# Weight sums in halves, early steps in another order, and turned integers of the feed-forward made 16 bits wide by GpSimd

## The chip, the cores and the metric

One core of a Trainium2 chip runs the whole kernel. The metric is the device time of one execution in microseconds (us). The engines are TensorE (PE in the rows; PEld is its loading of weights), VectorE (DVE), ScalarE (ACT), GpSimd (POOL) and SyncE (SP, which only issues transfers). Each engine takes its own instructions in their written order and waits on semaphores.

## What is computed

```python
x = x + cross_attention(layernorm(x), ctx)     # 32 batches, 100 queries, 361 keys (16 of them "dca" keys), 512 wide, 16 heads
x = x + ffn(layernorm(x))

def _weight_quant(w):
    scale = 1.0 / jnp.clip(jnp.mean(jnp.abs(w)), EPS)
    return jnp.clip(jnp.round(w * scale), -1, 1) / scale
def _act_quant(x):
    scale = 127.0 / jnp.clip(jnp.max(jnp.abs(x), axis=-1, keepdims=True), EPS)
    return jnp.clip(jnp.round(x * scale), -128, 127) / scale
gate = silu(bitlinear(x, w1)); up = bitlinear(x, w2)      # 512 -> 1408
return bitlinear(gate * up, w3)                           # 1408 -> 512
```

`bitlinear` is an RMS norm, the rounding of each row to integers up to 127, the rounding of the weights to -1, 0, 1, and a product. Keys and queries are normalised per head, as the rows are. The last 16 context rows of each batch (dca) are a second, small attention with weights of its own, whose result is added.

## The kernel before, in words

**Beginning (0 to about 81 us).** Weights come in by SP. DVE takes means out of them, ACT writes a rounded "high" part, DVE the "low" rest (`high_w`, `low_w`), since the attention's products are made of three products of such parts. The dca keys and values of all batches are made here (`project_dca_k`, `norm_dca`, `turn_dca`, `affine_dca`, `low_dca`, `copy_dca_v`) and stored to DRAM.

**Attention (to about 980 us).** Every engine has a function `body(b)`, which is written out for every batch b; in it stand steps of batches b-2 to b+2, so that the batches overlap. PE's order is projections of keys, values and queries, scores, turns of the softmax's result (`turn_p`) and the products with the values. ACT makes the exponentials (`softmax`) and copies the turned pieces (`copy_pt`); GpSimd makes the roots (`k_norm`, `q_norm`) and the low parts; DVE the row maxima, biases and variances. PE has one bank PT for turned pieces, so the next turn waits for ACT's copy. PE's turn of the dca weights (`turn_d`, L829) waits for ACT's `affine_k` (L1168), whose bank it takes.

**The feed-forward's weights.** Inside the attention ACT sums the weights' absolute values in 12 pieces of 1408 columns (`sum_piece`, L1084), six in each of batches 1 and 2, in groups of 2, 1, 2 and 1 (`SUMMED`), each loaded by ACT itself into one of two buffers RW. PE adds the sums in batch 3 (`WEIGHED`). Then 48 chunks of 352 columns are rounded by ACT (L1093), clipped by DVE (L1637) and made ternary by ACT (L1099), two chunks for each of batches 5 to 28 (`TERNARY`).

**Feed-forward (from about 980 us).** 25 tiles of 128 rows, `tbody(t)` on each engine. PE: `ups` (24 products into Z), `turn_t` of the next tile (4 turns, L985), `turn_h` of the tile before (11 turns, L1015), `down` of the tile before (11 products, L1026). Rounded values are held as float plus a large constant MAGIC, so the fraction is gone; PE turns them as 32-bit floats, and ACT's copy out of the bank (`copy_t` L1354, `h_copy` L1384) takes MAGIC off and writes bf16. ACT's order in a tile is `swish` of part 0, `round_z` of the tile before (1408 columns in one instruction, L1367), `swish` 1, `copy_t`, two `h_copy`, `square_z` 0, `swish` 2, `square_z` 1, the third `h_copy`, `square_t`, `square_z` 2. Sixteen of the tiles run in a hardware loop (`tsteps`), the rest are written out.

In the rows SG is what `swish` writes, WS the gated product (`hidden`, L1845), ZQ the rounded one, TZ the rounded input row, XQT and HQT the turned bf16 operands, and fs the small factors of each row.

Of the kernel before, what the change touches and what calls it, by code (L numbers as in the profile page):

```python
# [63 lines left out]
def build(nc, x, yT, ydT, wq, wk, wv, wkd, wvd, wo, bq, bk, bv, bkd, bvd, bo,  # L64
# [5 lines left out]
    with ExitStack() as ctx:  # L70
# [324 lines left out]
        def _(sp):  # L395
# [31 lines left out]

            def load_chunks(b):

                for q in pieces(TERNARY, b)[1::2]:  # L430
                    n, c = divmod(q, CHUNKS // 3)
                    sp.wait_ge(f_abs, 12)
                    sp.wait_ge(f_loaded[q % 2], 16 * (6 + q // 2))
                    need(sp, f_quant, q - 3)
                    sp.dma_start(chunk_place(q), raw[n][:, c * CHUNK:c * CHUNK + CHUNK]).then_inc(f_loaded[q % 2], 16)
# [1516 lines left out]
```

## Time and profile before

| | |
|---|---|
| median of 3 runs | 1223.16 us (1221.94 to 1223.54) |
| the profiled execution | 1221.55 us, of which its span is 1219.7 us |
| PE busy | 1150.0 us, 94% of the span, 10276 instructions |
| DVE busy | 985.8 us, 81% |
| ACT busy | 944.6 us, 77% |
| POOL busy | 742.2 us, 61% |

The busy share is a mean over stages with different limits, and a PE that reads busy need not be at its peak. "Granted clock" is the share of full speed that TensorE had: 1.00 is 2.4 GHz, 0.50 is 1.2 GHz, and what lies between is a mixture over the stretch.

### The profile page before, as it was taken

The numbers are of one execution on the slowest core, as the hardware profiler recorded it, in microseconds if no ns is written. First come the engines' busy times: TensorE is split into PE (matmuls) and PEld (weight loads), VectorE is DVE, ScalarE is ACT, GpSimd is POOL, SyncE is SP. The second block draws the span as 40 slices with busy tenths as digits, with TensorE's granted clock in tenths as the row PEclk, the third lists the DMA queues.
The fourth block names the chain that finished last, engine by engine and source line by source line (L and its number), as shares of the span: only waits on it lengthen the run. The fifth ranks groups of instructions, "written<-read, shape, count | busy, mean of one in ns | idle before, by whom it ended". The sixth has DMA issues, their size and how long they took to land.

```text
span 1219.7 us, 28942 instructions
## 1 busy us (share of the span) xinstructions
PE 1150.0 (94%) x10276; PEld 827.7 (68%) x10276; DVE 985.8 (81%) x2065; ACT 944.6 (77%) x2418; POOL 742.2 (61%) x518
## 2 busy tenths in 40 slices
PE   6588879999999999999999999999999799999997
PEld 2256657777777777777777777777776555555554
DVE  6967657888888898888888898888886568888885
ACT  2538787788888887888888887888887668888885
POOL 2486657777777787777777787777775122222221
PEclk9889889999999999999999999999999799999999
DMA  7033331221111212221111112221100101121110
GB/s 230 35 106 119 101 107 42 51 55 37 38 46 46 50 46 54 56 50 37 37 46 46 48 48 54 58 48 38 37 19 17 66 23 52 54 69 52 66 46 35
DMA packets 81437, 69.12 MB, mean 57 GB/s; under 512 B 48280, under 2 KB 62616, under 8 KB 81304
## 3 DMA queue, kind: packets, MB, share of 16 engines
q1 hardware_dynamic: 78520, 57.67, 17.3%
q10 hardware_dynamic: 2784, 9.71, 2.6%
q8 instruction: 80, 1.31, 0.5%
q14 instruction: 53, 0.43, 0.1%
HBM read 51.09 MB, written 16.25 MB: 55 GB/s over the span
## 4 chain that ended last, share of the span: by engine, by line
PE 83%; ACT 8%; DVE 3%; issue 2%; POOL 2%; DMA 1%; ACTq 0%; SPq 0%; DVEq 0%; POOLq 0%
PE PJ L669 31%; PE PT L806 12%; PE Z L1002 10%; PE Z L796 6%; PE CTX L821 6%; PE PJ L1026 5%; ACT Pb L1186 3%; PE CTX L839 3%; PE PJ L753 2%; PE PT L1015 2%; ACT PTs L1200 1%; POOL kr L529 1%; ACT RW L1084 1%; PE PJ L718 1%; PE CTX L1015 1%
## 5 line engine op out<-in xcount | busy, mean ns | idle before, releaser
L529 POOL TENSOR_TENSOR kr<-kvar,half 128x16 f32<-128x16 f32 (+1 forms) x96 | 318.6, 3319 | 74.1 <-DVE kvar L1537 66.7
L1186 ACT ACTIVATE Pb<-Z,nmax 100x345 f32<-100x345 f32 x512 | 279.3, 563 | 25.9 <-DVE SD L1565 22.8
L1570 DVE TENSOR_REDUCE nmax<-Z 100x2 f32<-100x690 f32 x256 | 221.5, 868 | 41.2 <-PE Z L796 41.2
L1200 ACT ACTIVATE PTs<-PT 128x400 f32<-128x400 f32 (+1 forms) x384 | 195.0, 508 | 65.7 <-PE PT L806 63.6
L806 PE MATMUL PT<-ident,Pb 100*128 100x100 f32 (+1 forms) x1536 | 208.2, 259 | 18.4 <-ACT PTs L1200 16.4
L806 PEld LDWEIGHTS PT<-ident,Pb 100*128 100x128 f32 (+1 forms) x1536 | 165.7, 149 | 74.0 <-issue 38.5
L1002 PE MATMUL Z<-W,XQT 128*128 128x512 fp8e4 (+1 forms) x600 | 127.4, 362 | 0.2 <-DVE WS L1845 0.2
L1186 ACT ACTIVATION_READ_ACCUMULATOR Pb<-Z,nmax 100x1 f32 x512 | 113.0, 221 | 0.0
L529 POOL TENSOR_TENSOR qr<-qvar,half 125x16 f32<-125x16 f32 x26 | 76.7, 2948 | 41.4 <-DVE qvar L1519 41.3
L1002 PEld LDWEIGHTS Z<-W,XQT 128*128 128x128 bf16 x600 | 58.5, 98 | 57.8 <-issue 1.7
L821 PE MATMUL CTX<-PTs,V 128*32 128x100 f32 (+1 forms) x3072 | 95.1, 257 | 0.0
L526 POOL TENSOR_TENSOR KT1low<-KF,KT1high 128x512 fp32r<-128x512 f32 (+1 forms) x48 | 58.4, 1216 | 57.8 <-DVE KT1high L1552 57.8
L526 POOL TENSOR_TENSOR KT0low<-KF,KT0high 128x512 fp32r<-128x512 f32 (+1 forms) x48 | 58.7, 1223 | 53.9 <-DVE KT0high L1552 53.9
L1530 DVE TENSOR_TENSOR Kb<-PJ,Bk 128x512 f32<-128x512 f32 (+1 forms) x96 | 65.7, 684 | 24.7 <-PE PJ L669 11.4
L627 POOL TENSOR_TENSOR fs<-fs,ones_half 128x2 f32<-128x2 f32 (+1 forms) x27 | 18.4, 681 | 106.2 <-DVE fs L1798 106.2
L821 PEld LDWEIGHTS CTX<-PTs,V 128*32 128x32 f32 (+1 forms) x3072 | 66.1, 112 | 24.1 <-issue 18.6
L529 POOL TENSOR_TENSOR fs<-fs,half 128x1 f32<-128x1 f32 (+1 forms) x52 | 32.2, 619 | 69.5 <-DVE fs L1821 69.5
L1168 ACT ACTIVATE KF<-PJ,norm 128x512 f32<-128x512 f32 (+1 forms) x96 | 72.2, 752 | 0.9 <-ACT RW L1084 0.9
L1155 ACT ACTIVATE Ksq<-Kb 128x512 f32<-128x512 f32 (+1 forms) x96 | 60.8, 634 | 11.6 <-DVE Kb L1530 11.6
L1026 PE MATMUL PJ<-W,HQT 128*128 128x512 fp8e4 x275 | 68.4, 383 | 0.0
L1845 DVE SCALAR_TENSOR_TENSOR WS<-Z,fs,SG 128x512 f32<-128x512 f32 (+1 forms) x75 | 52.6, 702 | 19.0 <-ACT SG L1375 18.2
L1542 DVE TENSOR_TENSOR Kb<-Kb,kr 128x512 f32<-128x512 f32 (+1 forms) x96 | 65.5, 682 | 1.0 <-POOL kr L529 1.0
(224 smaller groups left out, 3038.4 us busy)
## 6 DMA issues: line engine op xcount, KB each, us to landing
Yf<-yT SPq DMA_DIRECT2D x32, 361.0 KB, 3.5
XC<-x_scratch SPq DMA_DIRECT2D x25, 256.0 KB, 2.7
out<-OUT SPq DMA_DIRECT2D x25, 256.0 KB, 2.0
Xb<-x SPq DMA_DIRECT2D x25, 250.0 KB
x_scratch<-X SPq DMA_DIRECT2D x25, 250.0 KB
VB<-vd_scratch SPq DMA_DIRECT2D x256, 4.0 KB, 2.0
RW<-w1r ACTq DMA_DIRECT2D x4, 704.0 KB, 4.6
RW<-w2r ACTq DMA_DIRECT2D x4, 704.0 KB, 4.1
```

Of the source, the lines that this page charges most:

```text
L526: pool.tensor_tensor(dst, full, high.bitcast(F32), ALU.subtract).then_inc(ready, 1)
L529: pool.tensor_tensor(dst, src, half[0:rows, 0:n], ALU.pow).then_inc(ready, 1)
L669: mm = pe.matmul(out_, l, r, start=n == 0, stop=n == len(terms) - 1)
L796: mm = pe.matmul(S[j][0:S1, 0:SW], QT[i][r, g, S1 * (b[1] % 5):S1 * (b[1] % 5) + S1], KT[p][m][r, g, :], start=n == 0, stop=n == 2)
L806: mm = pe.transpose(PT[0:ROWS[c], j * S1:j * S1 + S1], Pb[0:S1, g % 2, j, c * P:c * P + ROWS[c]], ident[0:S1, 0:S1])
L821: mm = pe.matmul(CTX[HD * j:HD * j + HD, g * S1:g * S1 + S1], V[b[1] % 2][0:K, c, HD * h:HD * h + HD], PTs[CH * (g % 2) + c][0:K, j * S1:j ...
L1002: mm = pe.matmul(bank_[:, 0:NCOL[n]], XQT[t[1] % 2][:, c * P:c * P + P], W12[w][:, c * HID + NOFF[n]:c * HID + NOFF[n] + NCOL[n]], start=c ...
L1026: mm = pe.matmul(YB[:, :], HQT[:, k * P:k * P + P], W3[:, k * QD:k * QD + QD], start=k == 0, stop=k == HC - 1)
L1168: act.activation(KF[(b[1] + c) % 2][:, :, 0:R], src, ACT.Identity, bias=KB_, scale=KW).then_inc(kt_full, 1)
L1186: act.activation(Pb[0:S1, g % 2, j, :], S[j][0:S1, 0:MAIN], ACT.Exp, bias=nmax[:, h:h + 1], accum_out=rsum[b[1] % 2][:, h:h + 1]).then_inc ...
L1200: act.activation(PTs[CH * (g % 2) + c][0:ROWS[c], :], PT[0:ROWS[c], 0:GROUP * S1], ACT.Copy).then_inc(pt_copied, 1)
L1570: dve.tensor_reduce(nmax[:, h:h + 2], Z[0:S1, 2 * i:2 * i + 2, 0:MAIN], X, ALU.max, negate=True).then_inc(s_max, 1)
```

## The change

Four things are done together.

1. *Sums.* The 12 pieces become 24 halves of 704 columns. The first six are loaded by SP at the start, into the places of the later ternary weights (`RAW`), and are summed by ACT in the body before batch 0; the other 18 are loaded by SP and summed one after softmax 3 and one after softmax 11 of batches 0 to 8. PE adds them up in batch 9. The chunks follow in batches 11 to 22 (two each) and 23 to 30 (three each).
2. *Order of the beginning.* Of the dca steps, `norm_dca` and `turn_dca` go one body later, three of four `copy_dca_v` earlier, `affine_dca` later, `low_dca` behind `q_norm`; `low_w` of Wo goes earlier and the folding of the value bias later on DVE and PE.
3. *Turns.* GpSimd takes MAGIC off and writes 16-bit integers (bf16) into new tiles TI and ZI; PE turns these as an ordinary bf16 product with a bf16 identity `unit`; ACT's copies only copy. `round_z` becomes three instructions (512, 512, 384 columns).
4. *Loop.* The tiles in the hardware loop are written out.

```diff
+HALVES = 24
+EARLY = 6
-            with eng.Fori(0, (NT - 9) // 8) as i:
-                for k in range(8):
-                    body((i, 5 + k), True, True, True)
+            for k in range(1, NT - 4):
+                body((0, k), True, True, True)
-        SUMS = {1: range(0, 6), 2: range(6, 12)}
-        WEIGHED = (0, 3)
-        TERNARY = {5 + k: (None, 2 * k, None, 2 * k + 1) for k in range(CHUNKS // 2)}
+        SUMS = {k: (EARLY + 2 * k, None, EARLY + 2 * k + 1, None) for k in range((HALVES - EARLY) // 2)}
+        WEIGHED = (0, 9)
+        TERNARY = {11 + k: (None, 2 * k, None, 2 * k + 1) for k in range(12)}
+        TERNARY.update({23 + k: (None, 24 + 3 * k, 25 + 3 * k, 26 + 3 * k) for k in range(8)})
...
+            def sum_half(h):
+                act.wait_ge(f_loaded[h % 2], loads(h))
+                act.activation(half_place(h), half_place(h), ACT.Abs, accum_out=wabs[:, h:h + 1]).then_inc(f_abs, 1)
...
+            def whole_t(t):
+                pool.wait_ge(t_quant, tnum(t) + 1)
+                need(pool, t_turned, tnum(t))
+                pool.tensor_scalar(TI[:, :], TZ, MAGIC, None, ALU.subtract).then_inc(t_whole, 1)
+            def whole_z(t, n):
+                r = slice(NOFF[n], NOFF[n] + NCOL[n])
+                pool.wait_ge(z_rounded, 3 * tnum(t) + n + 1)
+                need(pool, h_turned, 3 * tnum(t) + n - 2)
+                pool.tensor_scalar(ZI[:, r], ZQ[:, t[1] % 2, r], MAGIC, None, ALU.subtract).then_inc(z_whole, 1)
             def tbody(t, loads, prepares, projects):
                 back(shift(t, 1))
+                if not final(t):
+                    whole_t(shift(t, 1))
+                if projects:
+                    for n in range(3):
+                        whole_z(shift(t, -1), n)
                 if prepares:
                     t_rsqrt(shift(t, 2))
                 roots(shift(t, 2))
...
-                pe.wait_ge(t_quant, tnum(t) + 1)
+                pe.wait_ge(t_whole, tnum(t) + 1)
-                    mm = pe.transpose(turned_bank(t)[:, c * P:c * P + P], TZ[:, c * P:c * P + P], ident[:, :])
+                    mm = pe.matmul(turned_bank(t)[:, c * P:c * P + P], TI[:, c * P:c * P + P], unit[:, :], start=True, stop=True)
...
+                pe.wait_ge(z_whole, 3 * T + n + 1)
-                    mm = pe.transpose(TB[n % 2][:, c * P:c * P + P], ZQ[:, t[1] % 2, k * P:k * P + P], ident[:, :])
+                    mm = pe.matmul(TB[n % 2][:, c * P:c * P + P], ZI[:, k * P:k * P + P], unit[:, :], start=True, stop=True)
...
-                act.activation(ZQ[:, k % 2, :], WS[:, k % 2, :], ACT.Copy, bias=MAGIC, scale=z_factor(t, QUANT)).then_inc(z_rounded, 1)
+                for n in range(3):
+                    r = slice(NOFF[n], NOFF[n] + NCOL[n])
+                    act.activation(ZQ[:, k % 2, r], WS[:, k % 2, r], ACT.Copy, bias=MAGIC, scale=z_factor(t, QUANT)).then_inc(z_rounded, 1)
...
                     if at(b, -1):
                         square_dca(2)
+                        copy_dca_v(0)
+                        for h in range(EARLY):
+                            sum_half(h)
+                        copy_dca_v(1)
                         high_w(Wq, wqf, wq_centred, 2, wq_high)
                         square_dca(3)
-                        copy_dca_v(0)
+                        copy_dca_v(2)
                         rsqrt_dca()
```

GpSimd's order in the beginning, before the change; kr, qr and xr are roots, KDTlow the low parts of the dca keys, Y1low that of batch 1's context, KT0low that of batch 0's keys:

```order
L529 TENSOR_TENSOR kr<-kvar,half 89x16
L526 TENSOR_TENSOR KDTlow<-Yd,KDThigh 128x4x128 x2
L526 TENSOR_TENSOR Y1low<-Yf,Y1high 128x722
L526 TENSOR_TENSOR KT0low<-KF,KT0high 128x4x128
L529 TENSOR_TENSOR qr<-qvar,half 125x16
L526 TENSOR_TENSOR KDTlow<-Yd,KDThigh 128x4x128 x2
L526 TENSOR_TENSOR KT0low<-KF,KT0high 128x4x128
```

And after it:

```order
L563 TENSOR_TENSOR kr<-kvar,half 89x16
L560 TENSOR_TENSOR Y1low<-Yf,Y1high 128x722
L560 TENSOR_TENSOR KT0low<-KF,KT0high 128x4x128
L563 TENSOR_TENSOR qr<-qvar,half 125x16
L560 TENSOR_TENSOR KDTlow<-Yd,KDThigh 128x4x128 x4
L560 TENSOR_TENSOR KT0low<-KF,KT0high 128x4x128
```

Two low parts of dca keys no longer stand ahead of Y1low.

ACT's order where the first sums of batch 1 stood (Pb an exponential, KF the keys with weight and bias, PTs a turned piece), before:

```order
L1186 ACTIVATE Pb,rsum<-Z,nmax 100x345
L1084 ACTIVATE RW,wabs<-RW 128x1408
L1080 DMA RW<-w1r 128x1408
L1084 ACTIVATE RW,wabs<-RW 128x1408
L1080 DMA RW<-w1r 128x1408
L1168 ACTIVATE KF<-PJ,norm 128x512
L1200 ACTIVATE PTs<-PT 89x400
L1205 ACTIVATE PdT<-PJ 128x200
```

And after:

```order
L1229 ACTIVATE Pb,rsum<-Z,nmax 100x345
L1131 ACTIVATE RW,wabs<-RW 128x704
L1211 ACTIVATE KF<-PJ,norm 128x512
L1243 ACTIVATE PTs<-PT 89x400
L1248 ACTIVATE PdT<-PJ 128x200
```

One sum of half the width stands ahead of KF in place of two whole ones and two transfers.

ACT's order in a tile of the feed-forward, before:

```order
L1375 ACTIVATE SG<-Z,fs 128x512
L1366 REGISTER_ALU
L1367 ACTIVATE ZQ<-WS,fs 128x1408
L1371 REGISTER_ALU
L1375 ACTIVATE SG<-Z,fs 128x512
L1354 ACTIVATE XQT<-PJ 128x512
L1384 ACTIVATE HQT<-PT 128x512
L1384 ACTIVATE HQT<-CTX 128x512
```

And after:

```order
L1416 ACTIVATE SG<-Z,fs 128x512
L1408 ACTIVATE ZQ<-WS,fs 128x512 x2
L1408 ACTIVATE ZQ<-WS,fs 128x384
L1416 ACTIVATE SG<-Z,fs 128x512
L1393 ACTIVATE XQT<-PJ 128x512
L1425 ACTIVATE HQT<-PT 128x512
L1425 ACTIVATE HQT<-CTX 128x512
```

The rounding is three rows in a line, and nothing else has moved.

## Rows read from the trace of the kernel before

**Rows 1.** The page's part on the chain that ended last, shares by engine.
```profile
PE 83%; ACT 8%; DVE 3%; issue 2%; POOL 2%; DMA 1%; ACTq 0%; SPq 0%; DVEq 0%; POOLq 0%
```

**Rows 2.** Busy time in stretches: length, PE, PEld, DVE, ACT, POOL, granted clock, DMA.
```profile
120.00:125.00 5.00, 5.00 (x38) 3.73 (x37) 2.88 (x5) 2.68 (x9) 2.12 (x2) 0.50 0.28 113
129.99:167.49 37.50, 29.07 (x273) 21.82 (x271) 21.57 (x47) 29.36 (x72) 22.06 (x12) 0.91 0.44 130
167.49:197.72 30.23, 27.10 (x277) 20.91 (x275) 20.03 (x42) 25.57 (x66) 17.10 (x10) 0.94 0.23 69
282.65:308.68 26.03, 25.42 (x273) 19.54 (x272) 23.68 (x49) 22.43 (x63) 21.82 (x13) 1.00 0.18 43
1012.90:1193.14 180.24, 179.65 (x1001) 101.39 (x1000) 153.21 (x381) 151.13 (x321) 46.92 (x101) 1.00 0.18 57
```

**Rows 3.** Waits, 90 to 200 us: us in total, times, longest.
```profile
PE PT L806 <- ACT PTs L1200: 8.8, 6, 3.5
PE PJ L829 <- ACT KF L1168: 6.4, 2, 3.2
```

**Rows 4.** Timeline at batch 1's first sums: start, duration, instruction, [idle before <- releaser].
```profile
116.04 1.38 ACT L1084 ACTIVATE RW<-RW 128x1408 f32<-128x1408 f32 x1 [0.41 <-ACT RW L1084]
118.81 0.41 PE L829 MATMUL PJ<-ident,DE 100*128 100x100 f32 x2 [3.19 <-ACT KF L1168]
```

**Rows 5.** Timeline of an undisturbed batch, the same two steps.
```profile
411.30 0.80 ACT L1168 ACTIVATE KF<-PJ,norm 128x512 f32<-128x512 f32 x1
412.32 0.39 PE L829 MATMUL PJ<-ident,DE 100*128 100x100 f32 x2
```

**Rows 6.** The beginning, timeline, PE and POOL.
```profile
60.56 0.77 PE L669 MATMUL PJ<-Wkhigh,Y1high 128*128 128x512 f32 x1 [6.62 <-POOL Y1low L526]
76.16 0.31 POOL L617 MEMSET KT1high<- 128x4 f32 x1 [3.79 <-DVE Wolow L1447]
```

**Rows 7.** The feed-forward's ring, timeline of one tile, all engines.
```profile
1061.94 0.60 ACT L1375 ACTIVATE SG<-Z,fs 128x384 f32<-128x384 f32 x1
1062.64 0.62 DVE L1845 SCALAR_TENSOR_TENSOR WS<-Z,fs,SG 128x384 f32<-128x384 f32 x1 [0.69 <-ACT SG L1375]
1063.74 0.63 ACT L1348 ACTIVATE Tsq<-TN 128x512 f32<-128x512 f32 x1 [0.15 <-DVE TN L1826]
1065.08 0.16 DVE L1796 TENSOR_REDUCE fs<-zsum 128x1 f32<-128x3 f32 x1 [0.25 <-ACT Zsq L1360]
1065.52 0.70 POOL L627 TENSOR_TENSOR fs<-fs,ones_half 128x2 f32<-128x2 f32 x1 [3.53 <-DVE fs L1798]
1066.96 1.47 ACT L1367 ACTIVATE ZQ<-WS,fs 128x1408 f32<-128x1408 f32 x1 [0.72 <-DVE fs L1809]
1066.96 0.49 DVE L1837 TENSOR_SCALAR TZ<-TN,fs 128x512 f32<-128x512 f32 x1
1067.33 0.20 POOL L638 TENSOR_TENSOR fs<-fs 128x4 f32<-128x4 f32 x1 [0.17 <-POOL fs L631]
1068.34 0.67 ACT L1375 ACTIVATE SG<-Z,fs 128x512 f32<-128x512 f32 x1
1068.49 0.42 PEld L1015 LDWEIGHTS PT<-ident,ZQ 128*128 128x128 f32 x4 [0.26 <-ACT ZQ L1367]
1069.86 0.61 ACT L1384 ACTIVATE HQT<-CTX 128x512 bf16<-128x512 f32 x1
1070.95 0.60 ACT L1375 ACTIVATE SG<-Z,fs 128x384 f32<-128x384 f32 x1
```

**Rows 8.** ACT's rounding of a 352-column chunk: ns min/median/max, first and last start.
```profile
L1093 ACT ACTIVATE RW<-RW,wscale x48: 586/589/649, 251.6 to 891.9; 128x352 f32<-128x352 f32 x48
```

**Rows 9.** GpSimd's instructions by form: busy us, mean ns | idle before.
```profile
L519 POOL MEMSET VB<- 128x512 f32 x2 | 1.0, 524 | 0.0
L513 POOL TENSOR_SCALAR_AFFINE_SELECT ident<-ident 128x128 f32<-128x128 f32 x1 | 0.3, 292 | 0.2 <-POOL ident L511 0.2
L526 POOL TENSOR_TENSOR KT0low<-KF,KT0high 128x512 fp32r<-128x512 f32 x32 | 38.7, 1210 | 40.4 <-DVE KT0high L1552 40.4
```

More of the change, by code:

```diff
@@ L238, in build @@
             sem(n) for n in ("mean_done", "root_done", "rms_done", "rms_weighed", "factored", "back_done", "z_rounded"))
-        t_bn, t_mv, t_var, t_rstd, t_normed, t_squared, t_largest, t_quant, t_turned, t_ready = (
-            sem("t_" + n) for n in ("bn", "mv", "var", "rstd", "normed", "squared", "largest", "quant", "turned", "ready"))
+        t_bn, t_mv, t_var, t_rstd, t_normed, t_squared, t_largest, t_quant, t_whole, t_turned, t_ready = (
+            sem("t_" + n) for n in ("bn", "mv", "var", "rstd", "normed", "squared", "largest", "quant", "whole", "turned", "ready"))
         gate_done, up_done, swish_done, z_done = (sem(n) for n in ("gate_done", "up_done", "swish_done", "z_done"))
@@ L426, in load_dca, with load_half @@
                                      :, :, u, :]).then_inc(vd_loaded[p], 16)
-            def load_chunks(b):
[L430 to L435, printed above, removed]
+            def load_half(h):
+                m, k = divmod(h, 2)
+                n, c = divmod(m, 4)
+                if h >= EARLY:
+                    sp.wait_ge(f_loaded[h % 2], loads(h) - 16)
+                    need(sp, f_abs, h - 3)
+                sp.dma_start(half_place(h), raw[n][:, c * HID + k * (HID // 2):c * HID + (k + 1) * (HID // 2)]).then_inc(f_loaded[h % 2], 16)
+            def load_chunks(b):
+                for q in pieces(TERNARY, b):
+                    if q is not None:
+                        n, c = divmod(q, CHUNKS // 3)
+                        sp.wait_ge(f_abs, HALVES)
+                        sp.wait_ge(f_loaded[q % 2], 16 * (HALVES // 2 + q // 2))
+                        need(sp, f_quant, q - 3)
+                        sp.dma_start(chunk_place(q), raw[n][:, c * CHUNK:c * CHUNK + CHUNK]).then_inc(f_loaded[q % 2], 16)
             def store_x1(t):
@@ L458, in _ @@
             load_dca((0, 0))
+            for h in pieces(SUMS, (0, 0)):
+                if h is not None:
+                    load_half(h)
             sp.wait_ge(o_ready, 1)
@@ L470, in body @@
                     store_x1(out_tile(prev2))
+                for h in pieces(SUMS, next1):
+                    if h is not None:
+                        load_half(h)
                 load_chunks(next1)
@@ L602, in body @@
                     if at(b, -1):
-                        low_dca(2)
-                        low_dca(3)
+                        for t in range(DT):
+                            low_dca(t)
                 if live(next1):
@@ L879, in body @@
                             project_dca_k(t)
+                    if at(b, -1):
+                        for t in range(DT):
+                            turn_dca(t)
                 if live(prev):
@@ L949, in body @@
                             project_dca_v(t)
-                        for t in range(DT):
-                            turn_dca(t)
                 if live(b):
@@ L1246, in body @@
                     if at(b, 0):
[L1247 to L1248 removed]
+                        copy_dca_v(3)
                 if live(prev2):
@@ L1353, in copy_t @@
                 need(act, up_done, 3 * (T - 1))
-                act.activation(XQT[k], turned_bank(t)[:, :], ACT.Copy, bias=-MAGIC).then_inc(t_ready, 1)
+                act.activation(XQT[k], turned_bank(t)[:, :], ACT.Copy).then_inc(t_ready, 1)
             def square_z(t, n):
@@ L1383, in h_copy @@
                 w = TURN[n] * P
-                act.activation(HQT[:, 4 * n * P:4 * n * P + w], TB[n % 2][:, 0:w], ACT.Copy, bias=-MAGIC).then_inc(h_ready, 1)
+                act.activation(HQT[:, 4 * n * P:4 * n * P + w], TB[n % 2][:, 0:w], ACT.Copy).then_inc(h_ready, 1)
             def tbody(t, loads, prepares, projects):
@@ L1676, in body @@
                     var_q(tile(next1))
+                    if at(b, -1):
+                        refine_dca()
+                        for t in range(DT):
+                            norm_dca(t)
                 if live(prev):
@@ L1695, in body @@
                         var_dca(0)
+                    if at(b, -1):
+                        low_w(Wo, wof, wo_high, o_ready)
                 if live(b):
```

112 lines of the change are left out of this document (50 added, 62 removed).

## The prediction

> **What bounds the kernel now.** I read the busy time by stretches first, then the waits of the stretch that stands out, then the chain, and last one tile of the feed-forward in order of time. The stretches' edges are ACT's copies of the finished context, one for each batch. Batches 1 and 2 take 37.50 and 30.23 us with PE busy for 29.07 and 27.10 and a granted clock of 0.91 and 0.94; a later batch of the same place in the pattern takes 26.03 us at 1.00 [rows 2]. So the attention is PE's once it runs, and its first batches are not. There PE waits 8.8 us for ACT's copies and 6.4 us for ACT's `affine_k` [rows 3], and the timeline shows what ACT does meanwhile: whole weight sums of 1.38 us with 0.41 us between them, after which PE starts its turn 3.19 us late [rows 4].
>
> The chain that ended last gives PE 83% [rows 1], and in the feed-forward PE is busy for 179.65 of 180.24 us [rows 2]. That reads as PE-bound, but the tile says otherwise. ACT's SG of part 2 starts at 1061.94 and again at 1070.95, a tile of 9.01 us. From it go WS on DVE (which had waited for SG), the normalised row, Tsq on ACT (which had waited for it), the last square, DVE's sum (which had waited for ACT), the root on POOL (which had waited for DVE), and DVE's factors, for which ACT's ZQ had waited 0.72 us. From ZQ at 1066.96 ACT runs without an idle moment through SG, XQT, two HQT and a square to the next SG at 1070.95, 3.99 us [rows 7]. That is a closed ring of ACT, DVE and POOL, and PE has no link in it. PE's loading of the turned weights in fact waits 0.26 us for ZQ [rows 7]. PE is just as long as the ring, not the ring.
>
> **The sums.** Batches 1 and 2 have 37.50 + 30.23 us against about 26.05 us each without sums (26.03 for batch 1's place [rows 2]; I take the same for batch 2): 15.6 us too much. The first stall of 3.19 us lies before that, in batch 0's second half, and the 5 us after it run at a clock of 0.50, so 2.5 us more are lost there [rows 2, 4]; with 0.8 for the smaller waits of rows 3 I take 6.5 us. Removed by taking the sums apart: 22.1 us. If other waits stood behind them it would be less; I bound it by 15 and 24.
>
> What the halves cost: 704 columns. From 352 columns in 0.589 us [rows 8] and 1408 in 1.47 [rows 7], a column costs 0.83 ns and an instruction 0.30 us; since the next instruction starts about 0.09 us before the end (ZQ 1.47, SG after 1.38 [rows 7]), 0.20 us of that counts in a row of instructions. A half is 0.59 + 0.20 us, less than two whole sums (2.8 us and two gaps of 0.41) by 2.8 us. Two sums made PE 3.19 us late, so some 0.6 us of ACT's delay is free there. In a quiet batch KF ends at 412.10 and PE's turn starts at 412.32, 0.2 us of slack with a chunk's step already ahead of it [rows 5]. So a half at that place costs 0.1 to 0.2 us of PE, twice in each of nine batches: +2 us (0 to 4). The six early halves, 4.8 us, stand in ACT's wait for the centred query weights; I count them at nothing. If their 2.2 MB of transfers delay one of the loads behind which the beginning stands, this cover is gone, for up to 4 us.
>
> The chunks of batches 23 to 30 come three to a batch, so at two places ACT has a rounding and a ternary step in a row (0.9 us) where one stood: by the same slack about 0.2 us of PE each, 16 times: +3 us (0 to 6).
>
> **The beginning.** PE's projection for batch 1 waits 6.62 us for Y1low, ahead of which POOL makes two KDTlow (1.2 us each by the same form in rows 9); they go behind it: 2.4 us. POOL then stands 3.79 us until Wolow is ready [rows 6], before the low part that batch 0's scores need; `low_w` of Wo now runs earlier, so this wait goes. The two add to 6.2 us if nothing comes late after them. Late next are POOL's four KDTlow in a row behind `q_norm` (5 us of POOL before the next low part of keys) and `norm_dca` on DVE, so I take 5 us (0 to 8). The value bias's folding moves out of the way at no cost, since its reader is batch 0's context.
>
> **The feed-forward.** PE's 15 turns of a tile get cheaper. PE isn't in the ring, so this is worth nothing. What is in the ring is ZQ in three instructions: two more at 0.20 us, +0.4 us in each of 22 full tiles, and 0.5 us for the last ones: +9 us (7 to 10). The copies lose their bias, which no row prices; I take 0 (a gain of 0.05 us each, four to a tile, would give back 5 us at most). Written-out tiles against the hardware loop: tiles of both kinds would have to differ in rows 7's period; I take 0.
>
> GpSimd is new in the path. After L638 ends at 1067.53 (TZ is done at 1067.45) it makes TI, ZI 0, ZI 1 and ZI 2 [rows 7]. With w for 512 columns, ZI 1 is ready at 1067.53 + 3w, four turns and the handoffs add about 0.4 (PE's loads take 0.42 for four now), and ACT wants the second HQT at 1069.86 + 0.4 = 1070.26. So POOL is hidden while w is below 0.78 us, and above it each 0.1 us costs 0.3 us a tile. Behind it on POOL stands the root of the next row, wanted after 1070.4. No row has this operation. A memory fill of 512 columns takes 0.524 us, below which a read and a write can't come, and the subtraction of two tiles 1.21 us [rows 9]. The nearest row is the one-input select over 128 columns, 0.292 us [rows 9]: if it too has some 0.83 ns to a column (an estimate, the fill's 0.524 us over 512 columns less a fixed part of 0.1), 512 columns are 0.61 us; if its excess grows with the width, 0.75. I take 0.68: hidden. For the share of w above 0.78 I add 1 us.
>
> By the Trainium skill, GPSIMD Engine Reference, section Engine selection, one-input work there is roughly at line rate, and section Elementwise — side-by-side cycle accounting puts a body with few operations at about one cycle of 1.2 GHz an element, which by itself makes 0.44 us an estimate for 512. The same table sends elementwise work to VectorE and gives 2.6 cycles an element for two inputs, by which 512 would take 1.1 us; the two-input row, 1.21 us [rows 9], agrees with that.
>
> **The sum.** -15.6 - 6.5 + 2 + 3 - 5 + 9 + 1 = -12.1 us. The profiled execution took 1221.55 us, so 1209.5; the median of the runs stands 1.6 us above it, which makes **1211 us**.
>
> **The rivals.**
> *PE bounds the feed-forward.* For it: the chain and 99.7% busy. Against: the ring without a gap, and PE's load waiting for ZQ. Then the +9 goes, and 15 turns at half of about 0.105 us (0.42 for four [rows 7]) save 0.8 us a tile, 20 us in all: 1211 - 29 = 1182.
> *GpSimd becomes the bound (the other side).* If a one-input instruction costs what the two-input one does, 1.21 us, the second HQT can start at 1067.53 + 3.63 + 0.4 = 1071.56, 1.3 us late, in a ring that has to wait for it each tile: +31 us over 24 tiles, 1241. It decides the sign from w = 0.96 us, where 24 tiles lose 13 us. For it: the subtraction of two tiles in rows 9. Against: the fill and the select. The skill's table of engines, just cited, is this rival's rule if its two-input figure held for all elementwise work.
> *The early gain fails.* The beginning finds another wait of the same length, and batch 0 stays slow: 5 + 6.5 us less, 1222 or 1223, about no change. For it: a beginning that hangs on many short waits. Against: both removed waits are on PE's or POOL's own path.
> *The change doesn't do what it says*, since the stalls in batches 1 and 2 are the transfers' (DMA share 0.44 in batch 1 [rows 2]) and not the sums': 1211 + 15.6 = 1227. Against: ACT, not a transfer, is what PE waited for.
>
> **How the numbers follow.** The forecast has 0.58 (its own range 1203 to 1219), PE as the bound 0.10, GpSimd 0.15, the failed early gain 0.12, the last 0.05. The range of 1196 to 1228 leaves out most of the first rival and of the second. A measurement tells apart about 0.2%, 2.4 us. Faster is the forecast, the first rival, most of the third and the mild cases of GpSimd: 0.79; the same 0.05; slower 0.16.
>
> **What would show it.** Right: batches 1 and 2 at 26 to 27 us with the clock at 1.00; the first scores at 76 us or so in place of 81; ACT's ZQ 9.4 us apart with PE idle 1 us of it; POOL's TENSOR_SCALAR of 512 columns below 0.78 us. Wrong: tiles of 9.0 us or less (the ring wasn't the bound, or two ACT instructions more cost nothing), tiles above 9.8 with ACT's HQT waiting for PE and PE for POOL (the second rival), a PE clock below 1.00 in the feed-forward, or ACT's sums still followed by idle PE.

## The result, and the profile after

The kernel after takes **1301.93 us** (median of 4 runs, 1301.18 to 1302.24) against 1223.15 before (1221.94 to 1223.54). The ratio is 1.0645, with a 95% interval of 1.0627 to 1.0663: slower by 79 us, where I had forecast 1211 us and a range up to 1228. The profiled execution has a span of 1300.4 us against 1219.7.

The page's share of the chain that ended last, of the kernel after, by engine; PE had 83% before [rows 1]:

```profile
PE 59%; ACT 16%; POOL 10%; issue 8%; DVE 4%; DMA 1%; SPq 0%; POOLq 0%; DVEq 0%; ACTq 0%
```

Busy time in stretches of the kernel after (length, PE, PEld, DVE, ACT, POOL, granted clock, DMA share, GB/s). Rows 1, 2 and 3 are the stretch after the first stall, batch 1 and batch 2, and row 4 is the feed-forward, at the same times as in rows 2:

```profile
120.00:125.00 5.00, 5.00 (x56) 3.97 (x57) 4.72 (x9) 4.52 (x14) 3.37 (x3) 1.00 0.02 5
126.48:153.14 26.66, 25.44 (x273) 19.49 (x272) 23.15 (x47) 22.59 (x63) 22.34 (x13) 1.00 0.18 46
153.14:179.67 26.53, 25.83 (x277) 20.00 (x276) 21.37 (x42) 22.59 (x62) 18.89 (x12) 1.00 0.22 56
1012.90:1193.14 180.24, 139.43 (x728) 65.49 (x726) 112.23 (x278) 119.00 (x261) 113.73 (x131) 0.91 0.14 44
```

Batches 1 and 2 went from 37.50 and 30.23 us [rows 2] to 26.66 and 26.53, at a full clock: that part came as forecast. The feed-forward is another matter. POOL, busy for 46.92 us of this stretch before, is busy for 113.73; PE fell from 179.65 to 139.43, and its clock from 1.00 to 0.91. (The stretch holds 20 tiles before and 14 to 15 after, which is why PE's busy time falls.)

The starts of ACT's copies of the finished context (one a batch) and of ZQ (one a tile) split the loss between the two profiled executions. The last context copy comes at 974.11 us, 7.6 earlier than before (981.72). From it to the first ZQ it takes 17.2 us in place of 12.65; from the first ZQ to the last 297.2 in place of 215.0; and behind the last 1.5 us more. -7.6 + 4.6 + 82.2 + 1.5 = +80.7, the difference of the spans. So the loss is behind the attention. All but a few us of it is between the ZQ of the 25 tiles, most of which stand 11.58, 12.88 or 13.08 us apart where they stood 9.01 apart.

The new GpSimd instructions by form, whole kernel (count, busy us, mean ns, idle before), answering the price that rows 9 were to bound:

```profile
L683 POOL TENSOR_SCALAR ZI<-ZQ 128x512 bf16<-128x512 f32 x50 | 73.7, 1491 | 1.1 <-ACT ZQ L1408 1.1
L677 POOL TENSOR_SCALAR TI<-TZ 128x512 bf16<-128x512 f32 x25 | 37.4, 1498 | 1.9 <-DVE TZ L1878 1.3
L683 POOL TENSOR_SCALAR ZI<-ZQ 128x384 bf16<-128x384 f32 x25 | 29.3, 1171 | 0.0
```

One subtraction of a constant over 512 columns takes 1.49 us, not 0.68. It is dearer than the two-input row of 1.21 us [rows 9], which I had taken for the upper bound. Three of the waits of the kernel after from 1000 to 1290 us (total, times, longest):

```profile
ACT HQT L1425 <- PE PT L1067: 44.6, 39, 1.7
PE CTX L1067 <- POOL ZI L683: 24.4, 23, 1.1
PE PT L1067 <- POOL ZI L683: 23.7, 23, 1.1
```

None of these was among the long waits before. One tile of the kernel after in order of time, to be read against rows 7 (start, duration, instruction, [idle before <- releaser]):

```profile
1129.67 1.84 ACT L1408 ACTIVATE ZQ<-WS,fs 128x512 f32<-128x512 f32 x3 [0.53 <-DVE fs L1850]
1130.25 1.50 POOL L677 TENSOR_SCALAR TI<-TZ 128x512 bf16<-128x512 f32 x1
1131.71 4.08 POOL L683 TENSOR_SCALAR ZI<-ZQ 128x512 bf16<-128x512 f32 x3
1131.80 0.40 PE L1037 MATMUL PJ<-unit,TI 128*128 128x128 bf16 x4 [0.80 <-POOL TI L677]
1133.26 0.40 PE L1067 MATMUL PT<-unit,ZI 128*128 128x128 bf16 x4 [1.06 <-POOL ZI L683]
1134.72 0.40 PE L1067 MATMUL CTX<-unit,ZI 128*128 128x128 bf16 x4 [1.06 <-POOL ZI L683]
1135.15 0.60 ACT L1425 ACTIVATE HQT<-CTX 128x512 bf16<-128x512 f32 x1 [0.86 <-PE CTX L1067]
1136.66 1.91 PE L1078 MATMUL PJ<-W,HQT 128*128 128x512 fp8e4 x4
1138.93 0.49 ACT L1425 ACTIVATE HQT<-PT 128x384 bf16<-128x384 f32 x1 [1.49 <-PE PT L1067]
1142.55 1.84 ACT L1408 ACTIVATE ZQ<-WS,fs 128x512 f32<-128x512 f32 x3 [0.32 <-DVE fs L1850]
```

TI, ZI 0 and ZI 1 follow each other on POOL without a gap, and each of PE's three turns waits for one of them, four short products after each 1.5 us. The second HQT starts 5.48 us after ZQ; before it was 2.90 (1069.86 less 1066.96) [rows 7]. Then comes a second thing: the four PJ products from 1136.66 take 1.91 us. In the next tile the same four take 1.03, and there the third HQT doesn't wait for PE. The granted clock in stretches of these two tiles (columns as above):

```profile
1131.00:1135.00 4.00, 1.08 (x14) 0.74 (x14) 2.69 (x6) 2.28 (x5) 4.00 (x4) 1.00 0.10 37
1136.00:1139.00 3.00, 3.00 (x11) 1.35 (x10) 2.07 (x5) 1.51 (x6) 0.34 (x1) 0.50 0.00 0
1143.00:1148.00 5.00, 2.29 (x20) 1.10 (x18) 3.57 (x8) 3.15 (x6) 4.97 (x5) 1.00 0.34 98
1148.00:1154.00 6.00, 6.00 (x33) 2.95 (x32) 3.62 (x11) 4.70 (x12) 2.53 (x4) 1.00 0.01 3
```

In the first tile PE is busy 1.08 us of 4 while it waits for POOL, and then works 3 us at 0.50, the lower of its levels (1.2 GHz); that tile is 12.88 us. In the second PE waits 0.59, 1.06 and 1.06 us for TI and the two parts of ZI (0.80, 1.06 and 1.06 in the first), no fall follows, and the tile is 11.58 us. So there were two theories to test for the size: GpSimd's duration in the ring, and a clock that falls after the gaps which it opens.

### The profile page after: what moved, and what is told of

Same layout as the page of the kernel before. It is cut to its first block, busy times and chain, and to the rows that moved or that the text cites. A ratio compares the mean times of both kernels' runs of the same rounds, so it can differ in the third digit from the quotient of the medians.

```text
span 1300.4 us, 28828 instructions
## 1 busy us (share of the span) xinstructions
PE 1164.6 (90%) x10276; PEld 812.5 (62%) x10276; DVE 985.7 (76%) x2066; ACT 963.4 (74%) x2492; POOL 885.5 (68%) x618
## 3 DMA queue, kind: packets, MB, share of 16 engines
q10 hardware_dynamic: 1056, 1.06, 0.3%
## 4 chain that ended last, share of the span: by engine, by line
PE 59%; ACT 16%; POOL 10%; issue 8%; DVE 4%; DMA 1%; SPq 0%; POOLq 0%; DVEq 0%; ACTq 0%
PE PJ L720 27%; PE PT L857 9%; ACT Pb L1229 6%; POOL ZI L683 5%; PE Z L847 5%; PE CTX L872 5%; PE Z L1054 3%; ACT PTs L1243 3%; PE CTX L890 3%; PE PJ L1078 2%; PE PJ L804 1%; ACT Zsq L1399 1%; POOL fs L658 1%; ACT KF L1211 1%; ACT Tsq L1387 1%
## 5 line engine op out<-in xcount | busy, mean ns | idle before, releaser
L1054 PE MATMUL Z<-W,XQT 128*128 128x512 fp8e4 (+1 forms) x600 | 142.6, 393 | 0.0
L683 POOL TENSOR_SCALAR ZI<-ZQ 128x512 bf16<-128x512 f32 (+1 forms) x75 | 102.1, 1384 | 1.1 <-ACT ZQ L1408 1.1
L1054 PEld LDWEIGHTS Z<-W,XQT 128*128 128x128 bf16 x600 | 61.2, 104 | 63.4 <-issue 10.8
L1078 PE MATMUL PJ<-W,HQT 128*128 128x512 fp8e4 x275 | 82.0, 440 | 0.0
```

The source lines that it names most:

```text
L683: pool.tensor_scalar(ZI[:, r], ZQ[:, t[1] % 2, r], MAGIC, None, ALU.subtract).then_inc(z_whole, 1)
L1054: mm = pe.matmul(bank_[:, 0:NCOL[n]], XQT[t[1] % 2][:, c * P:c * P + P], W12[w][:, c * HID + NOFF[n]:c * HID + NOFF[n] + NCOL[n]], start=c ...
L1078: mm = pe.matmul(YB[:, :], HQT[:, k * P:k * P + P], W3[:, k * QD:k * QD + QD], start=k == 0, stop=k == HC - 1)
```

## The experiments

**The attention's part alone.** The feed-forward is that of the kernel before:

```diff
-                if not final(t):
-                    whole_t(shift(t, 1))
-                if projects:
-                    for n in range(3):
-                        whole_z(shift(t, -1), n)
...
-    mm = pe.matmul(TB[n % 2][:, c * P:c * P + P], ZI[:, k * P:k * P + P], unit[:, :], start=True, stop=True)
+    mm = pe.transpose(TB[n % 2][:, c * P:c * P + P], ZQ[:, t[1] % 2, k * P:k * P + P], ident[:, :])
```

> The kernel after with the feed-forward of the kernel before (the turns by transposes of TZ and ZQ, ZQ rounded in one instruction, the loop kept); the sums in halves, the reordered first steps and the chunks stay. Theory A (the parts add up): in the two traces CT copies leave the attention 7.6 us earlier after the change, and everything lost is behind the last CT copy, so this kernel takes 1223.2 - 7.6 = 1215.6 us (1213 to 1218), its feed-forward tiles at 9.0 us each. Theory B (the attention part hands its gain back to the feed-forward, by its data or its place): 1221 to 1225. Theory C (the sums and chunks themselves slow the feed-forward): above 1225.

Measured: 1214.55 us (1213.07 to 1215.73), before 1222.73 beside it, ratio 0.9929 (0.9912 to 0.9946); tiles of 9.01 us. Theory A. The sums and the order are a gain of 8 us by themselves, and nothing of the loss is theirs.

**The turns alone.** The kernel before with `whole_t` and `whole_z`, PE's products on TI and ZI, the rounding in three and the tiles written out:

```diff
+                if not final(t):
+                    whole_t(shift(t, 1))
+                if projects:
+                    for n in range(3):
+                        whole_z(shift(t, -1), n)
...
-    mm = pe.transpose(TB[n % 2][:, c * P:c * P + P], ZQ[:, t[1] % 2, k * P:k * P + P], ident[:, :])
+    mm = pe.matmul(TB[n % 2][:, c * P:c * P + P], ZI[:, k * P:k * P + P], unit[:, :], start=True, stop=True)
```

> The kernel before with the feed-forward's turns made by GpSimd (TI and ZI as 16-bit integers, ZQ rounded in three) and the feed-forward's loop written out, as the change has it; sums and first steps as before. Theory A (the parts add up; all the loss is in the feed-forward): after 1301.9 less the attention part, which measured 1214.55 - 1222.7 = -8.2 by itself, gives 1310 us (1307 to 1313). Theory B (part of the loss needs the sums in halves beside it, for instance where chunks are made just ahead of the first tiles): below 1305.

Measured: 1310.49 us (1310.07 to 1311.59), ratio 1.0714 (1.0694 to 1.0734). Theory A: the two parts add. -8.2 and +87.9 make +79.7, and the change has +78.8. The same kernel with its hardware loop kept gave no time, so writing the loop out has no run of its own. But a tile is 9.38 us in the loop of the next experiment and 9.38 written out in the kernel with the copy, further down, so in a tile it is worth nothing.

**The rounding in three alone:**

```diff
-    act.activation(ZQ[:, k % 2, :], WS[:, k % 2, :], ACT.Copy, bias=MAGIC, scale=z_factor(t, QUANT)).then_inc(z_rounded, 1)
+    for n in range(3):
+        r = slice(NOFF[n], NOFF[n] + NCOL[n])
+        act.activation(ZQ[:, k % 2, r], WS[:, k % 2, r], ACT.Copy, bias=MAGIC, scale=z_factor(t, QUANT)).then_inc(z_rounded, 1)
...
-    pe.wait_ge(z_rounded, T + 1)
+    pe.wait_ge(z_rounded, 3 * T + 3)
```

> The kernel before with ZQ rounded in three instructions (512, 512 and 384 columns) instead of one; PE waits for all three as it waited for the one. The prediction's term: the ring of a tile has ACT in it and grows by 0.4 us, +9 us in 25 tiles, 1232 us (1230 to 1236). In the trace after, the three take 0.71 + 0.71 + 0.60 = 2.02 us where the one took 1.47: if ACT's time is wholly in the ring, +0.55 x 25 = +13.8, 1237. Rival (PE bounds the tile, busy 199.4 of 200 us there, and ACT has slack): 1223 to 1225.

Measured: 1231.88 us (1231.02 to 1232.37), ratio 1.0074 (1.0057 to 1.0090): +9.2 us. Two successive ZQ of this kernel in the timeline:

```profile
1041.55 1.84 ACT L1369 ACTIVATE ZQ<-WS,fs 128x512 f32<-128x512 f32 x3 [0.73 <-DVE fs L1811]
1050.93 1.84 ACT L1369 ACTIVATE ZQ<-WS,fs 128x512 f32<-128x512 f32 x3 [0.73 <-DVE fs L1811]
```

They are 9.38 us apart, and the three end 1.84 us after the first starts, where the one took 1.47 [rows 7]. All of these 0.37 us is in the tile, though PE was busy for 179.65 of 180.24 us before [rows 2]. So ACT's rounding is in the ring. By itself this does not take PE out of it, since PE waits for the rounding too. The kernel with the copy, further down, does: its turns on PE are the cheaper ones (PE is busy for 174.76 us from 1000 to 1190, against 182.28 here), and its tile is 9.38 us all the same.

**GpSimd writes 32-bit numbers** (in place, and PE turns them by transposes):

```diff
-    pool.tensor_scalar(ZI[:, r], ZQ[:, t[1] % 2, r], MAGIC, None, ALU.subtract).then_inc(z_whole, 1)
+    pool.tensor_scalar(ZQ[:, t[1] % 2, r], ZQ[:, t[1] % 2, r], MAGIC, None, ALU.subtract).then_inc(z_whole, 1)
```

> The kernel after, but GpSimd writes its result in place as 32-bit numbers and PE turns them by 32-bit transposes (280 ns each against 233 of the 16-bit product in the two traces). Theory A (the cost of 1.49 us is GpSimd's one pass over 512 columns, whatever it writes): the instructions stay within 0.1 us of 1.49, and with PE's longer turns the time is 1302 to 1315 us. Theory B (making 16-bit numbers is the dear part, as the two-input form that writes 32-bit ones takes 1.21 us): they fall to 1.2 us or less, the tile by at least 0.9 us, and the time to 1280 or less.

Measured: 1308.90 us (1306.82 to 1310.56), ratio 1.0703 (1.0685 to 1.0721). GpSimd's instructions by form in its feed-forward:

```profile
L680 POOL TENSOR_SCALAR ZQ<-ZQ 128x512 f32<-128x512 f32 x32 | 47.1, 1489 | 0.0
```

1489 ns against 1491. The narrower output neither costs nor saves anything on GpSimd; theory A.

**The price by itself.** 32 instructions behind GpSimd's last one in the kernel of the first experiment:

```diff
+    one(pool.memset(SA[:, :], 1.0))
+    one(pool.memset(S16[:, :], 1.0))
+    for w in (512, 256, 128):
+        A, B = SA[:, 0:w], S16[:, 0:w]
+        for _ in range(2):
+            one(pool.tensor_scalar(B, A, 1.0, None, ALU.subtract))
+        for _ in range(2):
+            one(pool.tensor_scalar(A, A, 1.0, None, ALU.subtract))
+        for _ in range(2):
+            one(pool.tensor_copy(B, A))
+        for _ in range(2):
+            one(pool.tensor_tensor(B, A, A, ALU.subtract))
+        for _ in range(2):
+            one(pool.tensor_tensor(A, A, A, ALU.subtract))
```

> The kernel of the first experiment with 32 instructions put behind GpSimd's last one, on two tiles of their own, one after the other: tensor_scalar (subtract one constant) and tensor_copy and tensor_tensor, from 32-bit to 16-bit and to 32-bit numbers, of 512, 256 and 128 columns. Only their durations are read. Theory A (GpSimd's pass has its own price per column, whoever works beside it): tensor_scalar of 512 takes 1.49 us here too, and about half at 256. Theory B (in the feed-forward it was slowed by the engines beside it): 1.2 us or less here. The prediction's figure was 0.68 us. For tensor_copy and for the two-input form: as tensor_scalar where the pass over columns is the price; well below 1.49 for the copy where the arithmetic is.

The timeline of GpSimd there; each line holds two instructions, so a duration is to be halved:

```profile
1200.90 0.52 POOL L683 MEMSET SA<- 128x512 f32 x1
...
1202.10 3.07 POOL L688 TENSOR_SCALAR S<-SA 128x512 bf16<-128x512 f32 x2
1205.25 3.06 POOL L690 TENSOR_SCALAR SA<-SA 128x512 f32<-128x512 f32 x2
1208.37 1.28 POOL L692 CAST S<-SA 128x512 bf16<-128x512 f32 x2
1209.74 2.16 POOL L694 TENSOR_TENSOR S<-SA 128x512 bf16<-128x512 f32 x2
...
1214.22 1.78 POOL L688 TENSOR_SCALAR S<-SA 128x256 bf16<-128x256 f32 x2
...
1217.93 0.86 POOL L692 CAST S<-SA 128x256 bf16<-128x256 f32 x2
```

For 512 columns: 1.53 us with a constant, 1.08 with two inputs, 0.64 for a plain copy, 0.52 for a fill. With the feed-forward's other engines idle or at their end the constant form is no cheaper than in the ring, so its neighbours aren't the cause. From 256 to 512 columns it pays 2.5 ns a column ((3.07 - 1.78) / 2 / 256), the copy 0.8. My estimate of 0.68 took the slope of a fill. It would have been right for the copy. The time of this kernel (1228.92 us, one run) has the added instructions at its end and says nothing.

**Another form on GpSimd: a copy.** The number is q + 1.5 x 2^23, whose low 16 bits are q as a signed integer:

```diff
-    pool.tensor_scalar(TI[:, :], TZ, MAGIC, None, ALU.subtract)
+    pool.tensor_copy(TI[:, :], low16(TZ))
...
-    pool.tensor_scalar(ZI[:, r], ZQ[:, t[1] % 2, r], MAGIC, None, ALU.subtract)
+    pool.tensor_copy(ZI[:, r], low16(ZQ[:, t[1] % 2, r]))
+def low16(v): return v.bitcast(mybir.dt.int16).rearrange("p (n two) -> p n two", two=2)[:, :, 0]
```

> The kernel after, but GpSimd makes TI and ZI by a copy in place of a subtraction: it reads the low 16 bits of each 32-bit number as a signed integer (the number is q + 1.5 x 2^23, so these bits are q) and writes it as bf16. The copy of 512 columns took 0.64 us in the measurement before, the subtraction 1.53. Theory A (the prediction's timetable holds and only the price of the instruction was wrong: below 0.78 us GpSimd is hidden and only the rounding in three costs, tiles of 9.4 us, the clock full): attention's 1214.5 + 9 for the rounding + 1, 1225 us (1221 to 1229). Theory B (any hand-over to GpSimd between ACT and PE costs, or reading every second 16-bit number is as dear as the subtraction): 1240 or more.

Measured: 1223.91 us (1220.74 to 1225.39, 10 runs), before 1223.93 beside it, ratio 1.0001 (0.9989 to 1.0012). GpSimd's form, and two successive ZQ in the timeline:

```profile
L686 POOL CAST ZI<-ZQ 128x512 bf16<-128x512 int16 x42 | 24.6, 613 | 0.0
```

```profile
1056.35 1.84 ACT L1411 ACTIVATE ZQ<-WS,fs 128x512 f32<-128x512 f32 x3 [0.90 <-DVE fs L1853]
1065.72 1.84 ACT L1411 ACTIVATE ZQ<-WS,fs 128x512 f32<-128x512 f32 x3 [0.90 <-DVE fs L1853]
```

Another form of GpSimd's instruction takes 78 us off the kernel after. The tile is 9.37 or 9.38 us, the same as with the rounding in three alone: at 0.61 us GpSimd is hidden.

**Between the two: the two-input form**, with a second input of one column read again and again:

```diff
-    pool.tensor_scalar(ZI[:, r], ZQ[:, t[1] % 2, r], MAGIC, None, ALU.subtract)
+    pool.tensor_tensor(ZI[:, r], ZQ[:, t[1] % 2, r], magic[:, :].to_broadcast([P, NCOL[n]]), ALU.subtract)
```

> The kernel after, but GpSimd subtracts the constant in its two-input form, the second input one column that is read again and again (1.08 us for 512 columns with two whole inputs in the measurement before, against 1.53). Theory A (above 0.78 us each 0.1 us costs 0.3 us a tile, as the prediction worked out): tiles of 9.4 + 3 x 0.30 = 10.3 us, 1225 + 24 x 0.9 = 1246 us, up to 15 more where PE's clock falls (1243 to 1261). Theory B (not the duration, but that GpSimd stands between the two engines): as after, 1290 or more.

Measured: 1244.44 us (1243.94 to 1245.53), ratio 1.0176 (1.0158 to 1.0195). By form and in the timeline:

```profile
L684 POOL TENSOR_TENSOR ZI<-ZQ,magic 128x512 bf16<-128x512 f32 x38 | 38.7, 1039 | 0.0
```

```profile
1050.53 1.84 ACT L1409 ACTIVATE ZQ<-WS,fs 128x512 f32<-128x512 f32 x3 [0.71 <-DVE fs L1852]
1060.73 1.84 ACT L1409 ACTIVATE ZQ<-WS,fs 128x512 f32<-128x512 f32 x3 [0.71 <-DVE fs L1852]
```

Tiles of 10.20 us for w = 1.04. With 11.57 for 1.49 (the next experiment, whose clock is full) the slope is 1.37 / 0.45 = 3.0 us of tile per us of w, and the line through these two points meets the 9.38 of a hidden GpSimd at w = 0.77. The prediction had worked out 3 and 0.78.

**The gaps filled.** The kernel after, with products whose results are thrown away:

```diff
+    if n < 2:
+        for _ in range(4):
+            pe.matmul(TB[n][:, :], unit[:, :], W3[:, 0:QD], start=True, stop=True)
     pe.wait_ge(z_whole, 3 * T + n + 1)
```

> The kernel after with 4 products of 512 columns, whose results are thrown away, given to PE ahead of each of its waits for the first and the second third of ZI (8 in a tile). They fill gaps of 0.8 and 1.1 us in which PE only waits. Theory A (the tiles of 12.9 to 13.1 us are those in which PE's granted clock falls after such gaps, and the ring by GpSimd alone is 11.6): the clock is granted in full, all tiles take 11.6 to 11.8 us, 24 x (12.4 - 11.7) = 17 us less, 1285 us (1280 to 1290). Theory B (the clock has no part; GpSimd's chain alone makes the longer tiles): no gain, 1302 us or more, by up to 25 x 0.5 = 12 us for the added work.

Measured: 1277.37 us (1275.19 to 1278.70), 24.6 less than the kernel after, ratio to before 1.0440 (1.0417 to 1.0463). Its feed-forward in a stretch, and the first turn of ZI and the four PJ products in the timeline:

```profile
1000.00:1190.00 190.00, 167.27 (x950) 77.92 (x948) 127.88 (x315) 136.35 (x294) 130.89 (x150) 1.00 0.14 47
```

```profile
1132.69 0.40 PE L1070 MATMUL PT<-unit,ZI 128*128 128x128 bf16 x4 [0.19 <-POOL ZI L683]
1135.68 1.03 PE L1081 MATMUL PJ<-W,HQT 128*128 128x512 fp8e4 x4
```

The clock is 1.00 over the whole stretch, the tiles are 11.57 us (the first ones 11.3), and first to last ZQ takes 274.4 us against 297.2: 22.8 us of the loss was the clock's. PE did more work in each tile, and the kernel got faster. Theory A, with the gain underestimated (I had 17, and a range that ended at 1280 us).

**TI alone on GpSimd.** The kernel before with its tiles written out; ZQ stays in one instruction and is turned as before:

```diff
+                if not final(t):
+                    whole_t(shift(t, 1))
...
-    mm = pe.transpose(turned_bank(t)[:, c * P:c * P + P], TZ[:, c * P:c * P + P], ident[:, :])
+    mm = pe.matmul(turned_bank(t)[:, c * P:c * P + P], TI[:, c * P:c * P + P], unit[:, :], start=True, stop=True)
```

> The kernel before (its loop written out) in which GpSimd makes TI alone, one instruction of 1.49 us in each tile; ZQ is rounded in one and turned as before. Theory A (what costs is where GpSimd's instruction stands: TI is made for the tile after next to GpSimd's idle time of 3.5 us a tile, and hides there; the three of ZI, 4.15 us between ZQ and PE's turns, are the loss): 1223 to 1227 us. Theory B (every microsecond that GpSimd is given in a tile lengthens it, since its roots stand in the ring behind it): 1.5 us x 25, 1250 to 1260.

Measured: 1241.74 us (1240.80 to 1242.90), ratio 1.0152 (1.0132 to 1.0173). Neither theory. Its timeline and its waits from 1000 to 1190 us:

```profile
1047.61 1.47 ACT L1383 ACTIVATE ZQ<-WS,fs 128x1408 f32<-128x1408 f32 x1 [0.65 <-DVE fs L1826]
1057.25 1.47 ACT L1383 ACTIVATE ZQ<-WS,fs 128x1408 f32<-128x1408 f32 x1 [0.64 <-DVE fs L1826]
```

```profile
PE PJ L1001 <- POOL TI L647: 17.5, 19, 1.1
```

9.64 us a tile, +0.63: TI isn't hidden by POOL's idle time, since PE wants it 0.9 us (17.5 / 19) before it is there, and XQT and HQT stand behind that turn on ACT. From the first ZQ to the last it takes 229.1 us in place of 215.0. Most of the rest stands ahead of the first ZQ: from the last context copy to there it takes 17.2 us where it took 12.65, just as in the kernel after. That is the first TI, for which PE waits in both kernels. Of the kernel after:

```profile
979.82 0.61 PE L1037 MATMUL PT<-unit,TI 128*128 128x128 bf16 x4 [3.67 <-POOL TI L677]
```

In the kernel before, PE's wait at this place is 1.23 us and its clock stays at 1.00. In the kernel with TI alone it is 3.66 us, and from 988.5 to 994, behind it, the clock is 0.50. So the 4.6 us that the change loses ahead of its tiles are TI's too, the wait and the clock together.

**Where the sums stand.** Two last kernels on the base of the first experiment. The first spreads the chunks:

```diff
-    WEIGHED = (0, 9)
-    TERNARY = {11 + k: (None, 2 * k, None, 2 * k + 1) for k in range(12)}
-    TERNARY.update({23 + k: (None, 24 + 3 * k, 25 + 3 * k, 26 + 3 * k) for k in range(8)})
+    WEIGHED = (0, 8)
+    TERNARY, q_ = {}, 0
+    for k_ in range(10, 29):
+        n_ = 3 if (k_ - 10) % 2 == 0 else 2
+        TERNARY[k_] = (None, q_, q_ + 1, q_ + 2) if n_ == 3 else (None, q_, None, q_ + 1)
+        q_ += n_
```

> The kernel of the first experiment (attention's part alone, 1214.55 us) with the same chunks in other batches: the scale one batch earlier, two or three chunks in batches 10 to 28 in turn (10 batches with a third one) and none in 29 and 30. In its CT copies batches 23 to 28 with three chunks cost 0.5 us each and 29 to 31, which had none in the kernel before, 3.5 together. Theory A (a third chunk costs 0.5 us in any batch, chunks in the last batches more): 10 x 0.5 = 5 us in place of 6.6, 1213 us. Theory B (a third chunk is free where ACT has slack and dear only near the end): 1208 to 1210. Theory C: no change.

The second moves the halves as well:

```diff
-    SUMS = {k: (EARLY + 2 * k, None, EARLY + 2 * k + 1, None) for k in range((HALVES - EARLY) // 2)}
+    SUMS = {k: (None, EARLY + 2 * k, None, EARLY + 2 * k + 1) for k in range((HALVES - EARLY) // 2)}
```

> The kernel of the run before, and the two halves that ACT sums in batches 0 to 8 moved from the first and third of a batch's four places to the second and fourth, where the chunks stand that cost nothing at two a batch. Theory A (the place of a half decides its cost; it cost 0.7 us a batch in batches 3 to 6): 2 to 4 us less than the run before. Theory B (the halves' added time on ACT is the cost, wherever they stand): no change.

Measured: 1215.67 us (1213.21 to 1216.95) for the first, ratio 0.9941 (0.9928 to 0.9955), which can't be told from the first experiment's 0.9929: its spreading gained nothing that can be measured. The second: **1209.07 us** (1207.23 to 1210.52), ratio 0.9882 (0.9866 to 0.9899), 6.6 less than the first, more than theory A had, and faster than both kernels of this case. PE's wait for PTs from 128 to 330 us, the row of the first and then that of the second:

```profile
PE PT L840 <- ACT PTs L1226: 3.2, 8, 0.5
```

```profile
PE PT L840 <- ACT PTs L1226: 0.2, 1, 0.2
```

Batches 1 to 3 take 26.11, 25.53 and 27.80 us there, against 26.74, 26.52 and 28.63. From the context copy of batch 0 to that of batch 9 the second takes 243.98 us against 250.45, so 6.5 us are gained where the halves stand. The work on ACT is the same; only its place is another. (The two profiled executions differ by only 2.6 us in all, because the last three batches took 4.0 us longer in that of the second; these batches also differ by 2 us between executions with the same attention.)

## Why the prediction was wrong, step by step

**The step that failed is the price of GpSimd's instruction, w.** The prediction chose 0.68 us, "hidden", from a fill and a select, and took the subtraction of two tiles, 1.21 us [rows 9], for the worst. Measured: 1.49 in the ring, 1.53 alone. The error was in the bound: nothing in rows 9 says that a subtraction with one input and a constant costs no more than one with two inputs. The two nearest rows were of another operation (a fill does no reading, the select covered 128 columns), and the only row of the same arithmetic was the one I left as a rival at 0.15. By the Trainium skill, GPSIMD Engine Reference, section Elementwise — side-by-side cycle accounting, about one cycle an element for few operations made 0.44 us for 512 columns, an estimate; none of the forms measured here takes so little. As a price per column, 0.83 ns, it agrees with the copy (0.8) and not with the constant form (2.5); its 1.1 us for two inputs agrees with the 1.08.

**What w does was right.** Hidden below 0.78 us, 3 us of tile for each us above: measured 9.38, 10.20 and 11.57 us at w of 0.61, 1.04 and 1.49. With the right w the rival "GpSimd becomes the bound" gives 3 x (1.49 - 0.78) = 2.1 us a tile, 51 us; first to last ZQ went from 222.4 us (copy) to 274.4 (gaps filled), 52.

**The clock had no term.** 22.8 us. The prediction named a clock below 1.00 in the feed-forward as a sign of being wrong, and gave it no price in the rival where PE waits. Together: 7.4 (rounding, in these tiles) + 52.0 + 22.8 = 82.2 us, which is what the tiles lost. The wait for the first TI, 4.6 us with its low clock, had no term either.

**Rounding in three, +9:** measured +9.2. **PE as the bound of the feed-forward, 1182:** refuted by the same run together with the copy's, whose cheaper turns leave the tile at 9.38 us.

**The attention.** One pair of traces is too little here, since the first context copy alone comes between 127.6 and 130.0 us in kernels with the same attention. Four traces have the attention of before (before, rounding in three, turns alone, TI alone) and seven that of the change (after, attention alone, 32-bit numbers, gaps filled, price by itself, copy, two-input form). Lengths in us, from the lowest to the highest, and the difference of the means:

| stretch | forecast | attention of before | of the change | difference |
|---|---|---|---|---|
| to the first scores | -5 | 80.6 to 82.2 | 80.8 to 83.7 | +1.4 |
| from there to batch 0's context copy | -6.5 | 46.8 to 48.7 | 44.4 to 45.6 | -2.5 |
| batches 1 and 2 | -15.6 | 67.7 to 68.2 | 53.2 to 53.3 | -14.8 |
| batches 3 to 10 (halves) | +2 | 222.0 to 222.2 | 225.5 to 225.6 | +3.4 |
| batches 11 to 22 | 0 | 326.4 to 326.5 | 326.2 to 326.6 | -0.1 |
| batches 23 to 28 (chunks) | +3 (for 23 to 30) | 164.8 | 167.8 to 168.2 | +3.1 |
| batches 29 to 31 | | 70.8 to 72.7 | 71.9 to 74.3 | +1.0 |

In sum the attention gives 8.4 us, as in the runs (8.2), where the prediction's terms make 22. The sums came as forecast. The rival by which the transfers were the cause is out with its 1227 us; but the change spread the transfers too (DMA share 0.18 in batch 1, where it was 0.44), so this gain alone does not tell the two apart. What speaks for the sums is that PE waited for ACT [rows 3, 4]. The halves and the chunks stayed within their ranges; that batches 29 and 30 had no chunks at all before is missing from the working of the second. The six early halves cost nothing: ACT's high part of Wq starts at 37.82 us behind them, where it started at 37.86.

**The beginning is where the rival of an early gain that fails was right.** Of 11.5 us, about 1 came. PE in the kernel after, from 45 to 85 us:

```profile
54.06 0.77 PE L720 MATMUL PJ<-Wkhigh,Y1high 128*128 128x512 f32 x1 [2.90 <-POOL Y1low L560]
...
67.21 0.62 PE L720 MATMUL PJ<-Wvhigh,Y0high 128*128 128x512 f32 x1 [4.33 <-DVE XNTlow L1543]
...
77.31 3.59 PE L756 MATMUL CTX<-wof,Bkd 128*128 128x512 f32 x8
80.84 0.41 PE L847 MATMUL Z<-KT0high,QThigh 32*100 32x362 f32 x4
```

The wait of 6.62 us for Y1low [rows 6] is down to 2.90. Three things stand against that. A wait of 4.33 us for XNTlow comes after it. PE's clock is low behind this wait: 0.89 from 68 to 81 us here and 0.77 from 68 to 83 in the kernel with the attention's part alone, against 1.00 from 68 to 81 in the kernel before; the first scores start at 80.84 in the one and 82.77 in the other. And the folding of the value bias (CTX<-wof,Bkd), which the prediction let move out of the way at no cost, now stands right ahead of the first scores, with PE busy on it from 77.31 to 80.84. The last operand of the scores, QTlow, is ready at 78.88 there, so without the folding they could start about 2 us sooner, an estimate that no run tests.

Even with w right the forecast would have been about 13 us too low: the copy's kernel has all of the rest of the change and is no faster than the kernel before.

## What to carry to other kernels

An unmeasured form of instruction gets the dearest nearby row as its likely price, not as its limit, and the forecast must carry what follows at twice that price: here 3 us of tile to each us, and PE's clock on top. Before another engine is put between two that hand over to each other, work out its threshold in the ring (0.78 us here) and look for the cheapest form that does the same: a copy of the low 16 bits takes 0.61 us where the subtraction takes 1.49. And where a short job on a loaded engine delays another, try its other places first: two halves moved by one place each were worth 6.6 us. A term of a few us, last, is to be read from several traces: the pair of this case's two kernels shows the first context copy 3.5 us earlier, the mean of all traces 1.0.
